# The queue of loads issues the expert weights only once the first table has landed

### What does this kernel compute?

```python
x = x + _L0_attn_ref(_layernorm(x), W_query, W_key, W_val, W_out)     # 16 heads, width 128
x = x + _L0_ffn_ref(_layernorm(x), Wr, br, W1, b1, W2, b2)
x = x + _L1_attn_ref(_layernorm(x), qkv_w, qkv_b, out_w, out_b)       # rotary
x = x + _L1_ffn_ref(_layernorm(x), w_gate, w_up, w_down)              # gated, hidden 384
# _L0_ffn_ref
logits = xt @ Wr + br
gates = entmax_bisect(logits)                                         # alpha 1.5, over 8 experts
h = relu(einsum('td,edf->etf', xt, W1) + b1[:, None, :])              # 8 experts, 128 -> 512
y = einsum('etf,efd->etd', h, W2) + b2[:, None, :]
out = einsum('etd,te->td', y, gates)
```

### What does the change do?

The queue of loads waits until `first` has landed and only then issues the four pieces of `w1`; what stands behind them in the queue comes behind them as before.

```diff
@@ -508,6 +508,7 @@
             load_tokens(0)
             load(first[:, :], t["first"], S["first_loaded"])
             load_tokens(1)
+            sp.wait_ge(S["first_loaded"], 16)
             load_weight(w1, "w1")
             if (0, 0) not in PACKED_BY_PE:
                 pack_parts(0, 0)
```

### What did one profiled run look like?

How to read it: one execution, slowest core, us unless ns; L and a number is a source line. 1 busy time by engine, 2 the same in 40 slices (tenths; PEclk the granted TensorE clock), 3 DMA queues, 4 the chain that set the end, 5 groups by cost and what they waited for, 6 DMA issues and landing times.

```text
span 148.4 us, 3280 instructions; the slowest of 8 cores (148.0 to 148.4 us)
## 1 busy us (share of the span) xinstructions
PE 141.4 (95%) x1254; PEld 108.3 (73%) x1254; DVE 96.8 (65%) x249; ACT 86.0 (58%) x168; POOL 35.2 (24%) x42
## 2 busy tenths in 40 slices
PE   7889999989999999999999999999999999999992
PEld 2277455555899995999998999998467756548392
DVE  6588987795927611463297715815979989536891
ACT  3159969766666495465753453355648859864230
POOL 7487991015180000011650100000220000010100
PEclk9999999999999999999999999999999999999999
DMA  5899649950000000000000060000000000000002
GB/s 81 235 265 280 249 150 129 355 207 0 2 4 0 0 0 4 0 0 4 0 0 4 0 211 3 0 7 0 0 4 0 0 0 4 0 0 4 0 0 71
DMA packets 4350, 8.45 MB, mean 57 GB/s; under 512 B 368, under 2 KB 2672, under 8 KB 4336
## 3 DMA queue, kind: packets, MB, share of 16 engines
q1 hardware_dynamic: 4336, 8.25, 19.2%
HBM read 6.41 MB, written 0.26 MB: 45 GB/s over the span
## 4 chain that ended last, share of the span: by engine, by line
PE 80%; DVE 6%; issue 5%; DMA 3%; ACT 2%; SPq 1%; POOLq 1%; POOL 0%; DVEq 0%; ACTq 0%
PE pair L627 20%; PE pair L599 9%; PE pair L577 7%; PE pair L564 6%; PE pair L611 5%; PE pair L615 5%; PE pair L612 5%; DMA x<-in_x 3%; PE pair L687 3%; PE pair L680 3%; PE pair L587 3%; PE pair L660 2%; PE pair L649 2%; PE pair L714 2%; ACT probs L738 1%
## 5 line engine op out<-in xcount | busy, mean ns | idle before, releaser
L948 DVE TENSOR_REDUCE top<-pair 128x4 f32<-128x1024 f32 x32 | 38.4, 1222 | 5.8 <-PE pair L564 5.7
L738 ACT ACTIVATE hidden<-pair,second 128x256 f32<-128x256 f32 x64 | 27.3, 475 | 23.0 <-PE pair L615 22.3
L738 ACT ACTIVATE probs<-pair 128x1024 f32<-128x1024 f32 x32 | 31.7, 1024 | 6.7 <-PE pair L577 6.4
L627 PE MATMUL pair<-w,hidden 128*128 128x128 f32 x256 | 34.5, 277 | 0.0
L627 PEld LDWEIGHTS pair<-w,hidden 128*128 128x128 f32 x256 | 31.4, 191 | 0.7
L611 PE MATMUL pair<-xM_hi,w_hi 128*128 128x256 f32 x64 | 20.6, 321 | 0.0
L962 DVE SCALAR_TENSOR_TENSOR x<-pair,gates,x 128x128 f32<-128x128 f32 x32 | 9.8, 346 | 14.6 <-PE pair L627 14.2
L615 PE MATMUL pair<-xM_lo,w_hi 128*128 128x256 f32 x64 | 18.1, 282 | 0.0
L612 PE MATMUL pair<-xM_hi,w_lo 128*128 128x256 f32 x64 | 18.0, 282 | 0.0
L599 PE MATMUL pair<-probs,val 128*32 128x256 f32 x256 | 17.0, 385 | 0.3 <-ACT probs L738 0.2
L587 PE MATMUL pair<-warm 128*128 128x512 bf16 x50 | 16.2, 437 | 1.0 <-DVE warm L1123 1.0
(11 more groups left out here) (117 smaller groups left out, 178.9 us busy)
## 6 DMA issues: line engine op xcount, KB each, us to landing
w<-in_w SPq DMA_DIRECT2D x8, 512.0 KB, 9.4
pack<-qk_parts SPq DMA_DIRECT2D x6, 256.0 KB, 2.7
third<-in_third SPq DMA_DIRECT2D x1, 898.0 KB, 10.1
wgu<-in_wgu SPq DMA_DIRECT2D x1, 384.0 KB, 10.3
first<-in_first SPq DMA_DIRECT2D x1, 256.5 KB, 5.0
x<-in_x SPq DMA_DIRECT2D x2, 128.0 KB, 3.8
out<-x SPq DMA_DIRECT2D x2, 128.0 KB, 1.8
wd<-in_wd SPq DMA_DIRECT2D x1, 192.0 KB, 9.0
```

Source lines behind the costliest of these rows:

```text
L627: last = mm(banks[WORK_BANKS["result", b, e][0]][:, tile * P:(tile + 1) * P], hidden[:, (NCH * b + c) % RING, tile * P:(tile + 1) * P], w2 ...
L738: return nc.scalar.activation(dst, src, func, **kw)
L948: v.tensor_reduce(top[b][:, g, :, columns_of].rearrange("p c j -> p j c"), pair_banks("score", l, b, g, p), AX, ALU.max).then_inc(S["max_d ...
```

### What were the times without the change?

| | before |
|---|---|
| time, median of 3 runs | 150.32 us (150.32 to 150.49) |
| time of the profiled execution | 150.22 us |
| its span on the slowest core (cores: 148.0 to 148.4) | 148.4 us |
| TensorE busy, of the span | 141.4 us, 95% |
| VectorE / ScalarE / GpSimd busy | 65% / 58% / 24% |
| granted TensorE clock | 1.0 of full speed (two cores 0.999) |
| issue to landing, table `first`, 256.5 KB | 5.0 us |
| issue to landing, tokens, 128 KB each, x2 | 3.8 us (median) |
| issue to landing, `w1` and `w2`, 512 KB each, x8 | 9.4 us (median) |
| chain that ended last | PE 80%, DVE 6%, issue 5%, DMA 3% |

### Faster or slower?

New time over old: 1.0059, so slower.

| | before | after |
|---|---|---|
| time, median of 20 executions each | 150.40 us | 152.76 us |
| lowest to highest | 149.90 to 153.75 | 150.53 to 155.19 |
| ratio, with 95% interval | | 1.0059 (1.0034 to 1.0085) |
| profiled execution, its span | 150.22, 148.4 us | 150.53, 148.7 us |
| spans of the cores in it | 148.0 to 148.4 us | 147.8 to 148.7 us |

The change makes the kernel slower. The ratio is taken over undisturbed executions alone and leaves out ten of the changed kernel's twenty. In all ten the slowest core has a mean granted clock of 0.965 to 0.989 while most others are at full clock. The experiments trace just this to late loads, so the medians of all, 1.6% apart, belong to the effect of the change as well. The same kernel once more, on the chip of the first experiments, gave a ratio of 1.0214 (1.0145 to 1.0283).

The account below looks back on a forecast made before the run. Loads bound the first 9 us, with TensorE nearly full in fixed order behind; a start about 0.5 us earlier, nearly all reaching the end, gave 150.3 - 0.5 = 149.8 us, range 149.3 to 150.5.

Parts of the forecast that it names:

- the loads ahead of w1 would land 1.6 and 1.9 us sooner: Load queue: with w1 held back, first lands at about 4.6 us, not 6.20, sequence 1's tokens at 5.0, not 6.89.
- a start 0.5 us earlier: TensorE's transposes start near 5.85 us instead of 6.22, VectorE's sequence 1 statistics at 6.1 instead of 6.9: about 0.5 us.
- nearly all of the start reaches the end: Behind the first 9 us TensorE is nearly full in fixed order, so nearly all of 0.5 us reaches the end.
- w1 arrives at 9, 11, 13 and 15 us, each piece ahead of its rounding: Issued from 4.7 us, w1's four pieces at 265 GB/s after about 2 us start-up precede ScalarE's rounding steps.
- The way to the other side: First lands near 6.2 us regardless, w1 starts 4 us later, ScalarE stalls about 1 us: 151.2 us; slower had 0.13.

Follow-up runs that it names:

- the first experiments: ScalarE's rounding steps read first without waiting for w1: in the changed kernel, 151.28 us profiled; in the kernel before, 151.14 us, ratio 1.0027.

### Why was the prediction wrong?

The prediction was 149.8 us, faster; measured were 152.76 us against 150.40 and a ratio of 1.0059 (1.0034 to 1.0085).

**The main cause.** The queue holds w1 (the expert weights) back until the table first has landed. Its four pieces start at a median of 5.4 us instead of 2.2, and w1 and what stands behind it in the queue come late on some cores. An engine in fixed order then waits, TensorE idles behind it, and on some cores its clock falls to half for several microseconds. The wait that the traces of the changed kernel show is ScalarE's, in its steps that round w1. One core of eight is enough, since the slowest core is the time. In a second trace of the changed kernel ScalarE waited 1.1 to 1.5 us for w1 on exactly four cores; these took 148.8 to 152.2 us, the others 147.5 to 148.0. With the queue waiting for the tokens of sequence 0 in place of first, so that w1 starts at 3.0 to 3.5 us, the waits are gone and the kernel took 150.63 us, ratio 0.9979 (0.9947 to 1.0010), while the changed kernel measured a second time stood at 1.0214 (1.0145 to 1.0283). The two were run on different chips, each against the kernel before on the same chip. So it is the length of the delay that costs, not a wait in the queue as such. ScalarE's wait is not the whole path: with ScalarE no longer waiting for w1, the changed kernel still took 151.28 to 156.62 us in four executions.

**Step: the loads ahead of w1 would land 1.6 and 1.9 us sooner.** Wrong, and the first step that failed. It took the bytes divided by the rate for the time, and put the rest down to w1 sharing the DMA engines. With w1 held back, first still took a median of 4.2 us from issue to landing (4.7 before), and the tokens of sequence 1 took 4.1 (4.6 before): 0.5 us each. First had been expected at 4.6 us and landed at a median of 5.4. The Trainium skill, DMA: Bandwidth & Descriptors, section "Two DMAs through the same engine are not ordered", says that within one queue of one DMA engine descriptors start in order but are pipelined. From that one may infer that loads behind take only a part of the time of those in front, and the 0.5 us agree with it. Half a microsecond was also all that the wait for the tokens of sequence 0 gave, with a median of 4.2 us for first.

**Step: a start 0.5 us earlier.** Wrong. VectorE's first maximum of attention scores, the step that closes the start of sequence 0, begins at a median of 11.43 us after and 11.40 before; in a second trace of the changed kernel it was 11.27. Of the eight cores two gained 0.6 to 0.7 us and three lost 0.4 to 0.5. On two of the cores first had landed at 4.0 to 4.1 us, so w1 went out before the tokens of sequence 1 had landed; on one of these they came at 6.3 us, as late as before. And the landing of the tokens of sequence 0, which the change does not touch, differed from core to core by 1 us (2.9 to 3.9 us; 2.8 to 3.7 before), more than the whole effect.

**Step: nearly all of the start reaches the end.** Not refuted: in the second trace the four cores of the changed kernel without a wait for w1 took 147.5 to 148.0 us, with the first maximum of scores at 10.9 to 11.4 us, against a median of 148.3 us for cores at full clock of the kernel before on the same chip. But the time is that of the slowest core, and its early start would have to come on all eight.

**Step: w1 arrives at 9, 11, 13 and 15 us, each piece ahead of its rounding.** Wrong, and the costliest. On the slowest core of the first trace after the change the first piece came at about 12.3 us and the last awaited one at 17.1. The estimate let w1 go at 4.7 us, where this core issued it at 5.5, took a start-up of 2 us and then 265 GB/s from the start; the core moved 53 GB/s in the fortieth of its span from 3.7 to 7.4 us and 195 in the next.

**The way to the other side** named this path, ScalarE's stall of about 1 us and 151.2 us, but for another reason (first landing near 6.2 us whatever stands behind it), and the chance given to slower was 0.13. The stall came with first at 5.4: 0.7 and 0.9 us on two cores of the first trace and 1.1 to 1.5 us on four of the second. It was short of two things. One is the clock: on a core where TensorE was busy for only 0.76 of 2 us, it was granted half speed, 1.2 GHz, in the next 2. On the slowest core of that trace an estimated 3.4 of the 4.3 us that it took beyond the cores without a wait went to the clock (some 6.8 us at half speed). The Trainium skill, TensorE: Matmul & The Clock Gate, section "HAM oscillation — how this bites in real kernels", tells of a kernel whose waits for loads throttle the engine so that the next work starts cold; the 0.50 in this trace agrees, though a core on which ScalarE waited 1.1 us kept 0.998. The other is that ScalarE is not the only one: with ScalarE freed of w1, the copy that packs queries and keys of sequence 1 took 6.07 us on a core and TensorE waited 0.85 us for it, and that kernel still gave 151.28 to 156.62 us.

How the loss divides between w1, that copy and the clock is not settled. With ScalarE freed, the copies ahead of all of w2 and half of w2 behind wd (a weight table of the last stage), the changed kernel had a ratio of 1.0005 (0.9960 to 1.0049). With ScalarE waiting for w1 and the same order it had 1.0035 (1.0006 to 1.0064), and the kernel before with this order 1.0053 (1.0008 to 1.0097). In that order, then, holding w1 back cost nothing that the runs can tell.

### What carries over to other kernels?

Before a bulk load is held back for a small one, read what the small one can gain from its time on an empty queue, not from bytes over rate. Here that was 0.5 us, and the wait cost 3.2 us of streaming on which ScalarE's rounding steps and the copy for TensorE depended. The slack of a load must be read on every core and for everything behind it in the queue, as the slowest core sets the time and one stall of a microsecond can also cost the clock.

### What did the runs show of the hardware?

- The load of first, 256.5 KB, took 2.8 to 4.6 us from issue to landing with only the tokens, 256 KB, beside it in the queue, and 2.9 to 5.0 us with w1 behind it. Both times the cores fall into two groups: 2.8 to 2.9 us (two cores), and 3.7 us or more (six cores).
- TensorE's clock fell to 0.50 behind a stretch of 2 us in which the engine was still busy for 0.76 us (or, on another core, 1.00 us), and it stayed there for about 3.4 and 6.8 us, estimated from stretches of 2 us. The waits of TensorE for ScalarE in these stretches were 1.22 and 1.24 us. Not every wait is followed by a fall: in the same trace ScalarE waited 1.1 us for w1 on a third core, and its mean clock stayed at 0.998.
- In the trace in which four cores waited for w1, they were cores 0, 2, 4 and 7, one of each neighbouring two. In the first trace of the changed kernel they were cores 1 and 3, but with the copies ahead of w2 they were cores 0, 1 and 3, so the pattern does not always hold. Its cause is open.
